# Start-up of a two-stage convolution kernel: straight programs for the first image, a two-copy gather table written in three parts, sigmoid functions loaded first

**Profile.** The page is one execution under the profiler, slowest core; times in us unless marked ns, Lnnn a source line. Parts: engine busy times, 40 slices in busy tenths (PEclk is TensorE's granted clock), DMA queues, the critical chain, the costliest instruction groups (busy, mean ns, idle before and its releaser), DMA issues. The chain is left out here.

```text
span 3008.4 us, 52425 instructions
## 1 busy us (share of the span) xinstructions
PE 2517.4 (84%) x10240; PEld 1249.9 (42%) x10240; DVE 2241.9 (75%) x8933; ACT 1869.6 (62%) x4482; POOL 2191.1 (73%) x2311
## 2 busy tenths in 40 slices
PE   7888888888888888888888888888888887888755
PEld 3444444443444444444443444444444443444322
DVE  2577777777778777777777777778777777777776
ACT  3666666666666666666566666666666666666533
POOL 0667777777777777777777777777777777777776
PEclk9999999898998999999999998999999999899865
DMA  1778887888887888877888878888878888878886
GB/s 32 219 232 256 256 247 232 256 253 253 256 242 236 256 251 255 256 234 243 259 250 255 258 232 245 259 252 254 260 230 249 259 250 254 256 221 245 251 251 185
DMA packets 366825, 725.05 MB, mean 241 GB/s; under 512 B 41933, under 2 KB 206694, under 8 KB 366566
## 3 DMA queue, kind: packets, MB, share of 16 engines
q0 software_dynamic: 184320, 604.13, 65.9%
q1 hardware_dynamic: 182246, 118.67, 13.0%
HBM read 621.83 MB, written 100.81 MB: 240 GB/s over the span
## 5 line engine op out<-in xcount | busy, mean ns | idle before, releaser
L293 POOL DMA_INDIRECT patch<-patches,idx x2304 | 2190.4, 951 | 803.1 <-issue 569.3
L646 DVE SCALAR_TENSOR_TENSOR partial<-patch,weight,partial 128x128 f32<-128x128 f32 x4608 | 1329.1, 347 | 639.9 <-ACT partial L312 637.8
L312 ACT ACTIVATE partial<-patch,weight 128x128 f32<-128x128 f32 x2304 | 714.2, 358 | 648.8 <-DMA patch<-patches,idx 532.7
L666 PE MATMUL turned<-ident,summed 128*128 128x128 f32 x2304 | 565.8, 325 | 334.2 <-DVE summed L646 317.2
L646 DVE SCALAR_TENSOR_TENSOR summed<-patch,weight,partial 128x128 f32<-128x128 f32 x2304 | 675.5, 338 | 0.1
L674 PE MATMUL conv<-sample,wconv 128*128 128x512 f32 x1152 | 660.8, 658 | 0.0
L666 PEld LDWEIGHTS turned<-ident,summed 128*128 128x128 f32 x2304 | 314.1, 145 | 810.8 <-DVE summed L646 556.9
L703 PE MATMUL gramian<-xg 128*128 128x512 f32 x1024 | 598.8, 669 | 4.0 <-ACT tT L348 2.6
L713 PE MATMUL acc<-sim,tT 128*128 128x512 f32 x1024 | 543.9, 614 | 1.9 <-DVE scaled L487 1.3
L320 ACT ACTIVATE sample<-turned 128x512 f32<-128x512 f32 x576 | 339.2, 589 | 295.4 <-PE turned L666 294.1
L325 ACT ACTIVATE relu<-gramian 128x512 f32<-128x512 f32 x512 | 303.9, 594 | 122.7 <-PE gramian L703 121.3
(11 more groups left out here) (80 smaller groups left out, 1420.8 us busy)
## 6 DMA issues: line engine op xcount, KB each, us to landing
patches<-xT SPq DMA_DIRECT2D x128, 640.0 KB, 9.8
patch<-patches,idx POOLq DMA_INDIRECT x2304, 3.7
x_in<-x_dram SPq DMA_DIRECT2D x32, 512.0 KB, 5.3
out_dram<-result SPq DMA_DIRECT2D x64, 256.0 KB, 3.8
wconv<-w_conv_dram SPq DMA_DIRECT2D x1, 576.0 KB, 4.1
wpred<-w_pred_dram SPq DMA_DIRECT2D x1, 135.0 KB, 2.8
grid<-grid_dram SPq DMA_DIRECT2D x1, 72.0 KB, 2.5
shift<-shift_dram SPq DMA_DIRECT2D x1, 72.0 KB, 3.2
```

The costliest lines, as they stand in the source:

```text
L293: nc.gpsimd.indirect_dma_start(patch[:, g % RING, j, :], None, tables[par], bass.IndirectOffsetOnAxis(ap=idx[:, par, col:col + 1], axis=0) ...
L312: last = nc.scalar.activation(partial[:, g % 2, j, :], patch[:, g % RING, j, 0:P], ACT.Copy, scale=weight[:, par, 0, col:col + 1])
L646: nc.vector.scalar_tensor_tensor(out=summed[:, g % SUMS, j, :] if c == 3 else partial[:, g % 2, j, :], in0=patch[:, g % RING, j, c * P:(c ...
L666: last = nc.tensor.transpose(turned[:, j * P:(j + 1) * P], summed[:, g % SUMS, j, :], ident[:])
```

**Old kernel.**

| what | value |
|---|---|
| median of 3 executions | 3016.1 us (3015.89 to 3018.85) |
| the profiled execution's own time | 3010.2 us |
| its span in the profile | 3008.4 us |
| first gather issued | 86.5 us |
| last gather issued | 2993.8 us |
| gathers | 2304 |

**Reference program.**

```python
# step A, for each image: xf is 128 channels x 1024 pixels
norm = jnp.sqrt(jnp.sum(xf * xf, axis=1, keepdims=True))
xn   = xf / jnp.maximum(norm, 1e-8)
sim  = jax.nn.relu(einsum('bcq,bck->bqk', xn, xn)) ** 2     # 1024 x 1024
t    = einsum('oc,bck->bok', conv_w, xf) + conv_b
x    = x + einsum('bqk,bck->bcq', sim, t)
# step B: deformable 3x3 convolution of _gn(x)
p    = p_0 + p_n + conv2d(x, w_p, b_p) + ad * p_n           # a position per pixel and tap
m    = sigmoid(conv2d(x, w_m, b_m)); ad = 2 * (1 - sigmoid(conv2d(x, w_ad, b_ad)))
# 4 corners of the padded image around each position, gathered and weighted
x_off = g_lt * gather(..) + g_rb * gather(..) + g_lb * gather(..) + g_rt * gather(..)
x    = x + conv2d(x_off * m * ad_m, w_conv, stride 3)
```

**Patch.** Four passes of the common slot code before image 0's gathers give way to a `start()` for each engine, in which image 1's norm, linear map and scales lie inside image 0's waits. The table row now holds two pixels (the pixel and the one below), and a gather reads two rows that follow each other, still 2 KB; the table is written in three parts, each as soon as its pixels are turned, for every image. `x[0]` is loaded in halves. A sigmoid of one column is run first on ScalarE. Two matmuls with no use for their results (`keep_busy`) stand in TensorE's first waits, and one before them. The loop over the other images keeps its slots.

```diff
-CORNERS = (0, 1, WP, WP + 1)
+BELOW = (0, WP)
+CORNER_AT = (0, 2, 1, 3)
-        tables = [nc.dram_tensor(f"patches{k}", [ROWS, 4 * P], ...) for k in range(2)]
+        tables = [nc.dram_tensor(f"patches{k}", [ROWS + 1, 2 * P], ...) for k in range(2)]
-        def schedule(engine, body, tail):
-            body(-2, 0, "NA", True)
-            body(-1, 1, "N", True)
-            body(-1, 1, "B", True)
-            body(-1, 1, "A", True)
+        def schedule(engine, start, body, tail):
+            start()
             body(0, 0, "NABC", True)
# SyncE
-                    sp.wait_ge(b_scalar, after(B_SCALAR, "xt2", i + 1))
-                    for k, c in enumerate(CORNERS):
-                        dst = tables[1 - par][FRONT - c:FRONT - c + QT * P, k * P:(k + 1) * P]
-                        sp.dma_start(dst.rearrange("(t p) c -> p t c", p=P), xT[:]).then_inc(table_written, 16)
+            def write_table(m, par, part):
+                t0, t1 = 4 * part, min(4 * part + 4, QT)
+                sp.wait_ge(b_scalar, after(B_SCALAR, f"xt{part}", m))
+                for k, c in enumerate(BELOW):
+                    dst = tables[par][FRONT - c + t0 * P:FRONT - c + t1 * P, k * P:(k + 1) * P]
+                    sp.dma_start(dst.rearrange("(t p) c -> p t c", p=P), xT[:, t0:t1, :]).then_inc(table_written, 16)
# ScalarE
+            def start():
+                act.wait_ge(filled, 2)
+                nc.scalar.activation(sig[:, 0, 0:1], ones[:], ACT.Sigmoid)
+                normalize(0, 0)
+                square(0, 0)
+                scale_t(0, 0, gramian, 1)
+                scale_t(0, 1, side, 2)
+                for u in range(NU):
+                    similarity(0, u)
...
+                    if u == 10:
+                        normalize(1, 1)
+                    if u == 12:
+                        square(1, 1)
+                pad(0, 0)
+                copy_pixels(0, 0)
+                scale_t(1, 0, gramian, 4)
+                copy_pixels(0, 1)
+                scale_t(1, 1, conv, 3)
+                copy_pixels(0, 2)
+                predict(0)
+                sigmoids(0)
+                for g in range(FIRST_UNIT, NG):
+                    slot(-1, 1, g, "A")
# VectorE: both first norms, image 0's mix, second norm, then
+                floor_norms(1)
+                invert(1)
+                for k in range(21):
+                    positions(0, 0, k)
+                scale_mix(1, 0)
+                add_input(1, 1, 0)
+                x1_stats(1, 1, 0)
# TensorE
+            def keep_busy(columns):
+                nc.tensor.matmul(turned[:, 0:columns], group_mean[:], x_in[:, 0, 0:columns], start=True, stop=True)
+            def start():
+                pe.wait_ge(first_half[0], 16)
+                keep_busy(CHUNK)
+                pe.wait_ge(norm_vector, after(NORM_VECTOR, "aggr", 0))
+                group_sum(2, mv[:, 1, 0:1], norm_tensor)
+                pe.wait_ge(norm_vector, after(NORM_VECTOR, "power", 0))
+                group_sum(2, spread[:, 1:2], norm_tensor)
+                keep_busy(HALF)
+                keep_busy(CHUNK)
+                pe.wait_ge(bias_loaded, 16)
+                linear(0, 0, 0, gramian)
+                pixel_norms(0)
+                linear(0, 0, 1, side)
+                gram(0, 0, 0)
+                for u in range(NU):
...
+                linear(1, 1, 1, conv)
...
+                pe.wait_ge(relu_made, NU)
+                linear(1, 1, 0, gramian)
...
+                turn_prediction()
+                gram(1, 1, 0)
+                for g in range(FIRST_UNIT, NG):
...
+                    slot(-1, 1, g, "A")
+                    gram_next(-1, 1, g, "A")
```

More of the change, by code:

```diff
@@ L83, in sem @@
             return ctx.enter_context(nc.semaphore(name))
-        tables = [nc.dram_tensor(f"patches{k}", [ROWS, 4 * P], F32, kind="Internal").ap() for k in range(2)]
+        tables = [nc.dram_tensor(f"patches{k}", [ROWS + 1, 2 * P], F32, kind="Internal").ap() for k in range(2)]
         ident = sb("ident", [P, P])
@@ L173, in program @@
         x_loaded = [sem(f"x_loaded{k}") for k in range(2)]
+        first_half = [sem(f"first_half{k}") for k in range(2)]
+        bias_loaded = sem("bias_loaded")
         norm_vector, norm_tensor = sem("norm_vector"), sem("norm_tensor")
@@ L223, in _ @@
         def _(sp):
-            sp.dma_start(x_in[:, 0, :], x[0]).then_inc(x_loaded[0], 16)
+            for h in range(2):
+                sp.dma_start(x_in[:, 0, HALF * h:HALF * (h + 1)],
+                             x[0, :, HALF * h:HALF * (h + 1)]).then_inc(first_half[h], 16)
             sp.dma_start(group_mean[:], group_in).then_inc(constants_loaded, 16)
@@ L237, in _ @@
             for t in tables:
-                for k, c in enumerate(CORNERS):
-                    for r0, r1 in ((0, FRONT - c), (FRONT - c + QT * P, ROWS)):
-                        if r1 > r0:
-                            sp.dma_start(t[r0:r1, k * P:(k + 1) * P], zeros[0:r1 - r0, :]).then_inc(table_ends, 16)
+                for k, c in enumerate(BELOW):
+                    for r0, r1 in ((0, FRONT - c), (FRONT - c + QT * P, ROWS + 1)):
+                        sp.dma_start(t[r0:r1, k * P:(k + 1) * P], zeros[0:r1 - r0, :]).then_inc(table_ends, 16)
             def store(n, h):
@@ L246, in store @@
                 sp.dma_start(dst, result[:, h, :]).then_inc(result_written[h], 16)
+            def write_table(m, par, part):
+                t0, t1 = 4 * part, min(4 * part + 4, QT)
+                sp.wait_ge(b_scalar, after(B_SCALAR, f"xt{part}", m))
+                for k, c in enumerate(BELOW):
+                    dst = tables[par][FRONT - c + t0 * P:FRONT - c + t1 * P, k * P:(k + 1) * P]
+                    sp.dma_start(dst.rearrange("(t p) c -> p t c", p=P), xT[:, t0:t1, :]).then_inc(table_written, 16)
+            def start():
+                for part in range(3):
+                    write_table(0, 0, part)
+                sp.wait_ge(x1_made, 2)
+                sp.dma_start(x_in[:, 0, :], x[2]).then_inc(x_loaded[0], 16)
             def body(i, par, stages, load):
@@ L257, in body @@
                 if "B" in stages:
-                    sp.wait_ge(b_scalar, after(B_SCALAR, "xt2", i + 1))
-                    for k, c in enumerate(CORNERS):
-                        dst = tables[1 - par][FRONT - c:FRONT - c + QT * P, k * P:(k + 1) * P]
-                        sp.dma_start(dst.rearrange("(t p) c -> p t c", p=P), xT[:]).then_inc(table_written, 16)
+                    for part in range(3):
+                        write_table(i + 1, 1 - par, part)
             def tail():
@@ L339, in square, with scale_t @@
                 nc.scalar.activation(xsq[:], xg[:, par, :], ACT.Square).then_inc(squared, 1)
-            def scale_t(n):
+            def scale_t(n, h, src, made):
                 act.wait_ge(scales_vector, after(SCALES_VECTOR, "inverse", n))
                 need(act, mixed, NU * n)
[L344 to L347, removed]
+                act.wait_ge(lin_made, made)
+                for t in range(4 * h, 4 * h + 4):
                     last = nc.scalar.activation(tT[:, t, :], src[:, (t % 4) * P:(t % 4 + 1) * P], ACT.Copy,
                                                 scale=inv2[:, t:t + 1])
-                    if t % 4 == 3:
-                        last.then_inc(t_made, 1)
+                last.then_inc(t_made, 1)
             def inverse_row(n, h):
@@ L367, in copy_pixels, with predict, sigmoids @@
                 act.wait_ge(b_tensor, after(B_TENSOR, f"xt{k}", m))
-                need(act, table_written, 64 * m)
+                need(act, table_written, 96 * m)
                 nc.scalar.activation(xT[:, 4 * k:4 * k + tiles, :].rearrange("p t c -> p (t c)"),
                                      small[:, 0:tiles * P], ACT.Copy).then_inc(b_scalar, 1)
+            def predict(m):
+                act.wait_ge(weights_loaded, WEIGHTS)
+                act.wait_ge(b_tensor, after(B_TENSOR, "conv", m))
+                nc.scalar.activation(pred[:], side[:, 0:CHUNK], ACT.Identity,
+                                     bias=bpred[:, 0:1]).then_inc(b_scalar, 1)
+            def sigmoids(m):
+                act.wait_ge(b_tensor, after(B_TENSOR, "predT", m))
+                nc.scalar.activation(by_chunk(sig[:]), predT[:, :, :, 2 * TAPS:NPRED],
+                                     ACT.Sigmoid).then_inc(b_scalar, 1)
+            def start():
[7 more added lines that the diff above has]
+                    similarity(0, u)
+                    if u == 6:
+                        inverse_row(0, 0)
+                    if u == 8:
+                        inverse_row(0, 1)
+                    if u == 10:
[12 more added lines that the diff above has]
+                    slot(-1, 1, g, "A")
             def slot(i, par, g, stages):
@@ L379, in slot @@
                     if g == 12:
[L380 to L383, removed]
+                        predict(m)
                     if g == 13:
```

(125 more changed lines are left out.)

32 lines of the change are left out of this document (15 added, 17 removed).

**Forecast.** GpSimd's gathers were taken to bound the kernel. Saving 16.5 us before the first gather and 8 us at image 1 gave 24.5 us, or 2991.6 us; predicted 2991 us, between 2983 and 3000 in 8 cases of 10.

**After the run.** The edit saved 1.1% of the run time.

| | before | after |
|---|---|---|
| median of 4 executions | 3015.99 us (3013.64 to 3018.85) | 2983.52 us (2978.90 to 2985.47) |
| ratio | | 0.9889, 95% interval 0.9876 to 0.9901 |
| profiled execution: its time / span | 3010.2 / 3008.4 us | 2982.77 / 2980.9 us |
| first gather issued | 86.5 us | 74.9 us |
| first gather of image 1 issued | 185.6 us | 165.2 us |

The kernel became 1.1% faster, 32.5 us by the medians.

What follows compares the result with a forecast made beforehand.

Steps and rivals of the forecast that it cites:

- GpSimd's cadence bounds the kernel: All gathers on GpSimd: 2304 at 0.95 us plus 0.30 us of issue fill 2880 of 2907 us; cost and count stay.
- Image 0's last mixing matmul at about 51 us instead of 58.9, the padding's end near 59: Start-up on TensorE: split linear map and earlier work save 8 us; padded image ends near 59 us instead of 67.
- First gather near 70 us, 16.5 us saved: Start of image 0: 8 us from earlier mixing, some 8 us more from the table landing before the indices; before, 86.5 us.
- the 1.5 us of the forecast: Image 0's start: indices come about 1.5 us sooner after the padding, with the table load of 1.28 us gone.
- The table load of 1.28 us leaves the path: Between image 0's padding and its indices: this load is gone, so indices come about 1.5 us sooner.
- 8 us at image 1: GpSimd's 8.8 us wait at image 1 for a late table nearly all goes, with earlier, smaller table and earlier VectorE sums.
- Later images barely wait for tables, nothing more booked: Image boundaries after image 1: gathers barely wait for tables, so no further saving was counted.
- A read across two table rows might be split (230 us): Strongest opposing case, all 2304 gathers: two pieces per pixel, 0.1 us more each, about 3222 us; slower overall had chance 0.05.

**Why the prediction was right in direction and too small.**

The forecast was 2991 us, 25 us faster, with a range from 2983 us; the kernel gained 32.5 us by the medians, 1.1% (ratio 0.9889, interval 0.9876 to 0.9901), which is at the edge of the range and by the ratio just below it. Faster was right; the step that failed is the one that put the waits at later images at nothing: they were 7.9 us. The main cause of the gain is that GpSimd's chain of 2304 gathers begins earlier and is no longer held at image boundaries by a table that lands late. The start-up programs alone measured 3004.5 us and the new table alone 2995.9 us, against 3016.8 us on the same chip: 12.4 and 20.9 us. That these sum to about the whole is not a proof of two separate gains: in the traces the two parts took away 15.1 and 20.6 us of waits, more than the 28.0 us of the whole, since both bring the first gather forward and both shorten the wait at image 1, and both had a slower cadence (8.7 and 5.9 us over all gathers), which is not explained.

- **GpSimd's cadence bounds the kernel.** Right. A gather's mean was 951 ns before and 950 after, 2304 of them, and the last gather moved by 28.3 us where the profiled time moved by 27.4.
- **Image 0's last mixing matmul at about 51 us instead of 58.9, the padding's end near 59.** Right in this execution, and in part by luck: it ended at 51.5 us and the padding at 59.25 us, but over five traces with the straight start-up programs the last mixing matmul ended between 49.7 and 54.8 us, and over two with the old ones at 54.7 and 58.9 us. The first Gram block started at 18.9 us instead of 23.4 and took 1.06 us instead of 2.08, which are the durations of this block at TensorE's 2.4 and 1.2 GHz levels (the windows print a granted clock of 1.00 for both stretches, so the level is read off the durations: with image 1's norms moved behind the prediction, a block took 2.08 us where the windows print 0.55). How much of that is owed to the added matmuls can't be told: in the kernel with the new table alone, whose start-up programs were those of before, the first block took 1.12 us too and started at 20.4 us, and with the added matmuls it started anywhere from 17.1 to 21.9 us. The Trainium skill, "TensorE: Matmul & The Clock Gate", section "Part 1: The HAM clock gate", says that the moment at which the clock rises is run-variable; by that the 4.2 us by which the two executions of the old start-up programs lay apart would be a matter of luck. The traces agree in that the same programs came that far apart; they don't show what set the clock.
- **First gather near 70 us, 16.5 us saved.** Missed: 74.9 us, 11.6 us saved. The step took image 1's work as free once the padding was done. But its pixel norms, 3.41 us at a granted clock of 0.55, stood in TensorE's queue ahead of the turning, which began at 61.7 us instead of 59.4, and ScalarE's two scalings of 1.14 us stood between the copies of turned pixels. With this work moved behind image 0's prediction the first gather came 14.3 us after the padding's start instead of 16.9, so this order cost 2.7 us of the 4.9 that were missing. The low clock is part of that cost: in the kernel with two copies in one piece, with the same order but a granted clock of 1.00, the norms took 1.84 us, the turning began 0.2 us after the padding's end, and the indices came 11.8 us after it, not 14.7. Another 0.9 us is the way from the indices to the first gather, which was not booked (73.99 to 74.92 us). And with the norms moved behind the prediction, the indices came 12.1 us after the padding's end against 12.6 before the change, 0.6 us sooner and not the 1.5 us of the forecast.
- **The table load of 1.28 us leaves the path.** Right: in the profile after, ScalarE loads a table only once, at 0.76 us, and the sigmoids run 0.04 us after their input. The Trainium skill, "ScalarE activation tables: per-element evaluation and per-set limits", section "What a function is on this engine", gives a load as 1283 ns; the traces agree, with 1283 ns for each.
- **8 us at image 1.** Right in size: 8.5 us went. The reason given, the late table, is what the trace of before shows: it landed at 184.8 us, and the indices were there at 176.0 us. But an early table alone would not have done. With the new table alone 5.9 us of wait stayed, now for image 1's indices, which come 65 to 66.5 us after VectorE's first partial sum (71.4 us with the start-up programs alone, where that sum began soonest after the first gather). With the start-up programs alone 0.4 us stayed. GpSimd comes to image 1 about 90 us after its first gather, so by these figures (an estimate) an early table leaves no wait if VectorE starts its sums up to about 23 us after the first gather. It started them 24.3 us after it before the change and 20.0 us after; it was 30.2 us with the new table alone, and 28.3 us where the first gather was pulled to 70.4 us and nothing was gained (2985.2 us); in both of these GpSimd waited at image 1.
- **Later images barely wait for tables, nothing more booked.** This is the step that failed, the term that the sum lacked. In the trace of before, 14 of the 30 later boundaries had waits beyond the cadence, up to 2.2 us each and 7.9 us in sum; after there were none. The rows hid them, since the waits were put down to VectorE's sums. The landing events show whose they were: each such gather began 0.85 to 0.89 us after its table's last landing, and over the later images the table landed a median of 0.56 us before GpSimd came, so that any delay became a wait. The forecast's own figures left room for it: of its 2907 us between the first and the last gather, 27 us were not cadence, and it named only the 8.8 us at image 1. The other 11 us or so are mostly gathers that took over 1 us. With the old table under the new start-up programs they were there again (5.2 us); with the new table alone they were not.
- **A read across two table rows might be split (230 us).** It did not happen: a gather took 950 ns on average, against 951.

The two misses have opposite signs: 4.9 us too much at the first gather, 7.9 us too little later, and 0.5 at image 1. With the forecast's 24.5 us they make the 28.0 us of the profiled pair, so part of its nearness is that they partly cancel. The remaining 5 us to the medians' 32.5 lie in the executions of before that have no trace, and stay open; they are the larger part of what the forecast fell short by. Likely they are more of the same waits, which was not shown.

Either half of the table's change would have done for the boundaries: with two copies written in one piece the kernel took 2988.0 us, with four copies in three parts 2986.7 us, both without a wait at a boundary.

**What to carry to other kernels.**

Where one engine's fixed cadence bounds a kernel (here a gather every 1.25 us), list every gap of that engine that exceeds the cadence, by the longest wait and not by the sum, and look at each hand-over between stages; behind a releaser that had long been done there can be a DMA, and its landing time tells. Time gained at the start counts only if the next hand-over can follow it: here the first gather's 4.5 us came back as a wait at image 1. A transfer's landing can be moved off the path by fewer bytes or by sending parts early, and one of the two may be enough.

**What the runs showed of the hardware.**

- Halving a table's bytes changed nothing in the gathers that run beside its writes: 950 ns and a median landing of 3.8 us after, 951 ns and 3.7 us before, at 228 and 240 GB/s over the span.
- Four writes of the whole table (640 KB each by the page) were issued over 8.0 us beside the gathers, and at image 4 GpSimd was still held for them 20.9 us after the first was issued; two such writes took 1.4 us to issue at image 1 (152.7 us) and landed 8.7 us after the first was issued, and no gather waited for them.
- Image 1's pixel norms, 16 matmuls of one column, took 3.41 us at a granted clock of 0.55 and 1.84 us at 1.00.
- GpSimd's cadence differed by execution: the mean distance between starts of gathers, over those below 1.27 us, was 1.2502 us in the kernels before and after and 1.2523 and 1.2525 us with the start-up programs or the table alone. Over 2303 gathers that is about 5 us; with the longer gathers counted too and the waits taken out, the two were 8.7 and 5.9 us above the kernel before. Neither change explains it, and it makes differences of a few us between these kernels uncertain.
- The kernel before varied from 3004.7 to 3024.8 us in 12 executions on one chip, the kernel after from 2978.9 to 2985.5 us in 4 on another. What makes the old one vary that much was not traced.
